# First chunk of a transformer block: x loaded in halves, normalisation and weight rounding shared between ScalarE and VectorE, product waits per half of x

### Which function is being tuned?

```python
def layernorm(x):                      # eps 1e-5, no affine part
    return (x - mean(x)) / sqrt(var(x) + eps)

q = relu(xn @ Wq.T + bq); k = relu(xn @ Wk.T + bk); v = xn @ Wv.T + bv   # xn = layernorm(x)
q_ = [q * sin, q * cos]; k_ = [k * sin, k * cos]      # 16 heads of 16
att = (q_ @ (k_.T @ v)) / max(q_ @ sum(k_), 1e-4)
x = x + layernorm(att @ Wo.T + bo)
h = layernorm(x)                       # then three layers of weights +1 and -1
h = relu(s0 * [h, -h] @ W0) * 2; h = relu(s1 * h @ W1) * 2; h = s2 * h @ W2
out = x + layernorm(h)                 # x: 2 x 4096 x 256, float32
```

### What was edited?

The load of the first x is cut in two DMAs with a semaphore each, and VectorE takes the moments of two tiles after each. ScalarE normalises tiles 0 and 1 of the first chunk, VectorE tiles 2 and 3. VectorE, not ScalarE, rounds the key and value weights (`wkv_hi`). `project_kv` of tile 0 of each of the chunks 0 to 7 starts at one low part and waits for the second one after three products.

```diff
@@ sync @@
-            sp.dma_start(xa[:].rearrange("p t e -> p (t e)"), x_c[0]).then_inc(s_xa, 16)
+            for i in range(2):
+                m = slice(2 * i * E, (2 * i + 2) * E)
+                sp.dma_start(xa[:].rearrange("p t e -> p (t e)")[:, m], x_c[0][:, m]).then_inc(s_x0[i], 16)
@@ tensor @@
-                for (lh, ll), (rh, rl) in pairs:
+                for i, ((lh, ll), (rh, rl)) in enumerate(pairs):
+                    if i == 1:
+                        second()
...
-                pe.wait_ge(s_xtl, a * KE + KE)
-                project_kv(a, 0, wide)
+                pe.wait_ge(s_xtl, a * KE + 1)
+                project_kv(a, 0, wide, lambda: pe.wait_ge(s_xtl, a * KE + KE))
@@ tensor, the same edit for chunk NB - 1 @@
@@ scalar @@
-            norm_x(0)
-            act.wait_ge(s_wkvf, 16)
-            nc.scalar.activation(wkv_hi[:], wkv_f, ACT.Copy).then_inc(s_whi, 1)
+            act.wait_ge(ln_a.s_nmr, 1)
+            for t in range(2):
+                nc.scalar.activation(xn[:, t, :], xa[:, t, :], ACT.Identity, bias=ln_a.nmr[:, t:t + 1],
+                                     scale=ln_a.rstd[:, t:t + 1]).then_inc(s_xn, 1)
@@ vector @@
-                dve.wait_ge(s_xa, a * 16 + 16)
+                dve.wait_ge(s_xa, a * 16)
...
-                dve.wait_ge(s_whi, n + 1)
+                if n == 0:
+                    dve.wait_ge(s_wkvh, 1)
+                else:
+                    dve.wait_ge(s_whi, n)
...
-            norm_x_stats(0)
+            for i in range(2):
+                dve.wait_ge(s_x0[i], 16)
+                moments(ln_a, [xa[:, t, :] for t in range(T)], (2 * i, 2 * i + 1))
+            variance(ln_a, 0)
             scale_shift(ln_a, 0)
+            dve.wait_ge(ln_a.s_nmr, 1)
+            for t in range(2, T):
+                nc.vector.tensor_scalar(xn[:, t, :], xa[:, t, :], ln_a.rstd[:, t:t + 1], ln_a.nmr[:, t:t + 1],
+                                        ALU.mult, ALU.add).then_inc(s_xn, 1)
+            dve.wait_ge(s_wkvf, 16)
+            nc.vector.tensor_copy(wkv_hi[:], wkv_f).then_inc(s_wkvh, 1)
             split_w(0)
```

More of the change, by code:

```diff
@@ L191, in build @@
         s_late = sem("late_loads")
+        s_x0 = (sem("x0_low_loaded"), sem("x0_high_loaded"))
         s_xa = sem("xa_loaded")
+        s_wkvh = sem("wkv_hi_ready")
         s_xr = sem("xr_loaded")
@@ L344, in mm, with passes @@
                 return nc.tensor.matmul(dst, lhs, rhs, start=start, stop=stop)
-            def passes(dst, pairs, acc_open=False):
+            def passes(dst, pairs, acc_open=False, second=lambda: None):
                 last = None
                 n = 0
-                for (lh, ll), (rh, rl) in pairs:
+                for i, ((lh, ll), (rh, rl)) in enumerate(pairs):
+                    if i == 1:
+                        second()
                     for u, v in ((lh, rh), (lh, rl), (ll, rh)):
@@ L368, in project_q, with project_kv @@
                                       for k in range(KE)]).then_inc(s_qp, 1)
-            def project_kv(a, t, banks):
+            def project_kv(a, t, banks, second=lambda: None):
                 if t >= len(banks):
@@ L374, in project_kv @@
                 passes(banks[t % len(banks)][:], [((xt_hi[:, k, m], xt_lo[:, k, m]), (wkv_hi[:, k, :], wkv_lo[:, k, :]))
-                                      for k in range(KE)]).then_inc(s_kvp, 1)
+                                      for k in range(KE)], second=second).then_inc(s_kvp, 1)
             def sum_kv(a, t):
```

### What did one profiled run look like?

The page is one execution under the profiler, slowest core; times in us unless marked ns, Lnnn a source line. Parts: engine busy times, 40 slices in busy tenths (PEclk is TensorE's granted clock), DMA queues, the critical chain, the costliest instruction groups (busy, mean ns, idle before and its releaser), DMA issues.

```text
span 1001.2 us, 18322 instructions
## 1 busy us (share of the span) xinstructions
PE 959.9 (96%) x6897; PEld 573.7 (57%) x6897; DVE 655.7 (65%) x1416; ACT 425.4 (42%) x837; POOL 101.8 (10%) x125
## 2 busy tenths in 40 slices
PE   9999759989999999999999999999999999999995
PEld 8777635565555656555564646464645455555543
DVE  4797858767659485765838585858585857565231
ACT  4777354444544434454433333433333343434231
POOL 1010110202001020200102020202020111101000
PEclk9999969989999999999999999999999999999998
DMA  7111010021210212111011203020211111111011
GB/s 240 43 63 62 24 64 22 23 83 24 64 43 0 84 21 84 21 48 37 10 57 20 74 11 84 13 71 29 55 41 42 42 42 42 21 42 21 22 22 21
DMA packets 16436, 45.82 MB, mean 46 GB/s; under 512 B 3472, under 2 KB 5776, under 8 KB 16400
## 3 DMA queue, kind: packets, MB, share of 16 engines
q1 hardware_dynamic: 14096, 36.95, 10.8%
q0 software_dynamic: 2304, 8.39, 5.0%
HBM read 28.56 MB, written 16.78 MB: 45 GB/s over the span
## 4 chain that ended last, share of the span: by engine, by line
PE 82%; DVE 11%; issue 3%; ACT 2%; DMA 0%; POOLq 0%; DVEq 0%; ACTq 0%
PE ffp L344 44%; PE wp L344 18%; PE yp L344 14%; PE yp L414 3%; DVE att L1042 3%; DVE att L1037 2%; PE wp L434 2%; DVE ln_stats L925 1%; DVE xt_lo L970 1%; PE acc L383 1%; DVE h_lo L920 1%; PE wp L360 1%; DVE att L1047 1%; PE wp L414 1%; ACT h_hi L736 0%
## 5 line engine op out<-in xcount | busy, mean ns | idle before, releaser
L344 PE MATMUL ffp<-h_hi,w 128*128 128x512 f16 x1024 | 388.8, 380 | 4.5 <-DVE h_lo L920 4.5
L344 PE MATMUL ffp<-h_lo,w 128*128 128x512 f16 x1024 | 388.1, 379 | 0.0
L920 DVE SCALAR_TENSOR_TENSOR h_lo<-ffp,h_hi 128x512 f16<-128x512 f32 x192 | 130.3, 681 | 213.9 <-ACT h_hi L736 213.9
L736 ACT ACTIVATE h_hi<-ffp 128x512 f16<-128x512 f32 x192 | 113.9, 593 | 275.6 <-PE ffp L344 275.6
L344 PEld LDWEIGHTS ffp<-h_hi,w 128*128 128x128 f16 x1024 | 100.0, 98 | 141.1 <-DVE h_lo L920 23.0
L344 PEld LDWEIGHTS ffp<-h_lo,w 128*128 128x128 f16 x1024 | 100.2, 98 | 111.1
L344 PE MATMUL yp<-w,h_hi 128*128 128x256 f16 x512 | 115.6, 275 | 4.5 <-DVE att L1047 4.5
L344 PE MATMUL yp<-w,h_lo 128*128 128x256 f16 x512 | 115.4, 275 | 0.0
L1042 DVE RECIPROCAL att<-att 128x512 f32<-128x512 f32 x32 | 107.2, 3351 | 0.5
L1353 POOL DMA_DIRECT2D out<-fo x16 | 14.2, 890 | 620.7 <-ACT fo L742 620.7
L720 ACT ACTIVATE v_f<-kv,pos_cols 128x264 f32<-128x264 f32 x128 | 56.7, 509 | 16.6 <-DVE kv L977 16.0
(11 more groups left out here) (161 smaller groups left out, 1446.8 us busy)
## 6 DMA issues: line engine op xcount, KB each, us to landing
xa<-x SPq DMA_DIRECT2D x16, 512.0 KB, 3.2
pos_rows<-pos_rows_in SPq DMA_DIRECT2D x16, 512.0 KB, 4.5
x1n<-x SPq DMA_DIRECT2D x16, 512.0 KB, 3.2
out<-x1n SPq DMA_DIRECT2D x16, 512.0 KB, 5.0
out<-fo POOLq DMA_DIRECT2D x16, 512.0 KB, 5.0
h_hi<-k SPq DMA_DIRECT2D x2, 512.0 KB, 6.3
qsc<-wkv_t SPq DMA_DIRECT2D x1, 512.0 KB, 5.5
h_lo<-k SPq DMA_DIRECT2D x1, 512.0 KB, 4.8
```

The lines of the kernel that those rows point to most:

```text
L344: return nc.tensor.matmul(dst, lhs, rhs, start=start, stop=stop)
L736: nc.scalar.activation(dst, hidden_bank(n)[:], ACT.Relu).then_inc(s_hh, 1)
L920: return nc.vector.scalar_tensor_tensor(out=dst, in0=src, scalar=scalar, in1=hi, op0=sign_op, op1=ALU.subtract)
```

### How long did it take before?

| | |
|---|---|
| time, median of 3 runs | 1002.13 us (1001.78 to 1002.85) |
| profiled execution, its own time | 1002.87 us |
| its span in the trace | 1001.2 us |
| TensorE busy | 959.9 us, 96% of the span |
| VectorE busy | 655.7 us, 65% |
| ScalarE busy | 425.4 us, 42% |
| GpSimd busy | 101.8 us, 10% |
| chain of waits that ended last | TensorE 82%, VectorE 11%, issue 3%, ScalarE 2% |
| granted TensorE clock, mean | 0.983 |

### Faster or slower?

Run time stayed within half a per cent, down by 0.45%.

| | before | changed |
|---|---|---|
| time, median | 1002.33 us (6 runs, 1001.50 to 1003.77) | 997.28 us (6 runs, 996.74 to 999.80) |
| ratio | | 0.9955, 95% interval 0.994 to 0.9969 |
| profiled execution, its own time | 1002.87 us | 999.80 us |
| its span in the trace | 1001.2 us | 998.1 us |
| TensorE busy | 959.9 us | 958.4 us |

The changed kernel is 5.05 us faster by the medians; the two profiled executions are 3.1 us apart. Its times spread over 3 us, and those of the kernel before over 2.3 us, so a single pair of executions says little to the tenth. Of the 3.1 us by which the spans differ, 1.5 are TensorE's busy time (959.9 to 958.4 us) and the rest is idle time.

The account below looks back on a forecast made before the run. TensorE, 96% busy, was taken as the bound, so the shift carries to the end: 3.1 us of holes, 0.1 at the start and 0.05 per chunk sum to 3.5, 1002.1 - 3.5 = 998.6 us, range 997.0 to 1000.2.

Parts of the forecast that it names:

- The holes: TensorE's idle time ahead of the first product: 0.41 us gone in each of six chunks, some 0.65 in chunk 1, 3.1 us.
- The 0.05 us for a shorter first product: Per chunk, an estimated 0.05 us from a first product no longer starting into an empty pipe (0.51 us, the third 0.39).
- the 0.65 forecast: Chunk 1, idle 1.57 us ahead of its first product: loses some 0.65 us, as the first low part is ready sooner.
- The start-up, forecast 0.1 us: First chunk: fillers and opening products run without a hole until 12.52 us, so only about 0.1 us, 0.2 at most.
- The faster pace: Chunk 0's first product lasts 0.80 us, chunk 1's 0.50; if the faster pace begins sooner, up to 1 us more.
- The rival: Next chunks' sums, biases or buffers become the new wait, VectorE nearly full; ends near 1001.8 us (within 0.2%: 0.12).
- The total: Whole kernel: 1002.1 - 3.5 = 998.6 us, range 997.0 to 1000.2; faster by over 0.2% 0.86.

### Why was the prediction right, and where it missed?

The main cause of the measured outcome is the split wait in chunks 1 to 7. TensorE stood idle ahead of every chunk until VectorE had written both low parts of the transposed x; now it begins with the first and forms three products while the second is made. With this alone put into the kernel before, the time fell from 1002.28 to 999.6 us (ratio 0.9965, interval 0.9951 to 0.9978). The start-up alone (x in halves, shared normalisation, rounding on VectorE, split wait in chunk 0) gave 1001.03 us (ratio 0.9983, interval 0.9974 to 0.9992). By the ratios 3.5 and 1.7 us make 5.2, and the whole change measured 4.5 us in the first comparison (0.9955) and 3.8 in the second (0.9962); by the medians 2.7 and 1.25 us make 3.9, against 5.05 and 3.6. Within this noise the two parts add up.

**The holes, forecast 6 x 0.41 + 0.65 = 3.1 us, plus 0.05 us a chunk.** Right in mechanism, too large per chunk. With the split wait alone, the six chunks from 1 to 7 took 2.07 us less than before, 0.35 us each, not 0.46. The holes of 0.41 to 0.47 us did not go whole: where chunk 3 begins, the product starts 0.12 us behind the end of the sums. The 0.05 us for a shorter first product did not come: it lasts 0.49 us, not 0.51. Chunk 1, where the hole was 1.57 us, gave 0.6 us (0.98 us is left in that kernel), close to the 0.65 forecast. In the traces the part is worth 2.5 to 2.7 us by chunk 7, against 3.1 + 7 x 0.05 = 3.45.

**The start-up, forecast 0.1 us (0.2 at most).** This step missed: "TensorE runs its 36 filler products until 1.25 + 7.91 = 9.16 us". The forecast took this end, and the end of the opening products at 12.52 us, for the moment at which TensorE is free, and so saw no hole up to 12.59 us. Both ends are modelled, and they hid two waits. In the kernel before ScalarE's normalisation was done at 7.02 + 2.08 = 9.10 us, and the transposes started behind it; the weight load (PEld) of the first product names a wait for VectorE's low part:

```profile
7.02 2.08 ACT L696 ACTIVATE xn<-xa,ln_a_nmr,ln_a_rstd 128x256 f32<-128x256 f32 x4 [0.44 <-DVE ln_a_nmr L952]
...
9.24 1.94 PE L360 MATMUL wp<-ident,xn 128*128 128x128 f32 x8
...
12.59 0.29 PEld L344 LDWEIGHTS ffp<-wkv_hi,xt_hi 128*128 128x128 f32 x1 [0.22 <-DVE xt_lo L970]
```

In the changed kernel the normalised x is ready at 6.57 + 1.09 = 7.66 us. Now the fillers bound the transposes, and these start at 8.96 us, before the modelled end of the fillers:

```profile
6.57 1.09 ACT L765 ACTIVATE xn<-xa,ln_a_nmr,ln_a_rstd 128x256 f32<-128x256 f32 x2 [0.44 <-DVE ln_a_nmr L959]
```

The first product started at 12.04 us instead of 12.59. Of these 0.55 us, 0.28 are those of the transposes (9.24 to 8.96), and 0.26 the split wait in chunk 0: with the full wait put back there the product started at 12.30 us. The start-up alone was 1.70 us ahead at chunk 7 of the first trace of the kernel before (90.67 against 92.37 us), but 1.0 us ahead of the second.

**The faster pace, "up to 1 us more".** The prediction named it as a possibility and left it out of the sum. Products of chunk 0 last 0.63 us at first and 0.39 later (weight loads 0.33 and 0.19 us), though the granted clock reads 1.00 throughout. That reading is no measurement: the record of the granted clock kept with each of the eight traces has its first entry, full level, within 0.1 us of the step and nothing ahead of it. Where the record does show the lower level, in the changed kernel from 138.7 to 142 us (granted clock 0.50), products of 512 columns last 0.63 us and start 0.43 us apart, as they do in chunk 0 ahead of the step:

```profile
138.77 0.63 PE L348 MATMUL ffp<-x_lo,w 128*128 128x512 f16 x1
139.19 0.63 PE L348 MATMUL ffp<-x_hi,w 128*128 128x512 f16 x1
```

So the step is TensorE's rise from 1.2 to 2.4 GHz, and the filler products on zeros, which run from 1.25 us on, brought it in none of the eight traces. It came at 17.8 and 16.0 us in the two traces of the kernel before, at 14.1 in both of the changed kernel, at 12.6 with the start-up alone. At the start of chunk 1 the first trace of the changed kernel is 2.62 and 1.85 us ahead of the two traces of the kernel before; less the earlier first product and the 0.6 us of chunk 1's hole, 1.5 and 0.6 us of this are the pace, so the 1 us named lies between them. The whole of it cannot be kept: where it came at 12.6 us, TensorE later stood 0.55 us for ScalarE's `q_all`. Behind this is a price of the change that the prediction did not name. With x normalised sooner, chunk 1's x is loaded from 7.69 us instead of 9.12, but takes 7.0 us to land in the first trace of the changed kernel, instead of 3.7, and VectorE begins chunk 1's moments at 14.70 us instead of 13.66. The row of the kernel before, and that of the changed kernel:

```profile
13.66 1.40 DVE L925 BATCH_NORM_STATS2 ln_a_stats<-xa 128x6 f32<-128x256 f32 x4
```

```profile
14.70 1.40 DVE L932 BATCH_NORM_STATS2 ln_a_stats<-xa 128x6 f32<-128x256 f32 x4 [1.25 <-DMA xa<-x]
```

They begin at 13.98 us in the second trace of the changed kernel and at 15.17 us with the start-up alone. Why the load lands so late is not shown.

What fixes the moment of the step in pace is not settled. That a short hole ahead of the first real product holds it back was tried twice: with the hole closed by one more filler the kernel before took 1002.79 us, no faster (step at 16.4 us); with the hole put back into the changed kernel the step came at 17.6 us, but the times stayed at 998.69 us. The Trainium skill, page "TensorE: Matmul & The Clock Gate", section "What's actually happening", has the moment vary from run to run, as it depends on the phase at which the kernel starts. The two traces of the kernel before agree that it varies, with 17.8 and 16.0 us; these 1.8 us are wider than the plus or minus 500 ns given there. But the three traces with the whole start-up (12.6, 14.1, 14.1) lie apart from the five others (16.0 to 17.9), so phase alone is not shown to be all of it. In those five TensorE stood idle at least once between its 36 fillers and the first real product, ahead of the transposes or of that product; in the three no such wait is to be seen. That any such hole delays the step fits all eight traces, and no run tests it by itself.

**The rival, that the next chunk's sums, biases or buffers swallow the holes.** It did not come true as stated. TensorE kept its gain through the chunks in which VectorE prepares weights: with the split wait alone, the lead grew from 0.4 us at chunk 1 to 2.5 at chunk 7. A smaller collision did: in the changed kernel's first trace the lead fell from 2.62 us at chunk 1 to 2.24 at chunk 2, since VectorE's small operations there met GpSimd's products of q and the sines (`qsc`). Two 128x4 operations took 0.97 and 1.25 us instead of 0.16, normalisation came late, and TensorE waited 0.44 us for `q_all`:

```profile
32.46 1.09 PE L366 MATMUL wp<-ident,xn 128*128 128x128 f32 x8 [0.44 <-ACT q_all L717]
```

The Trainium skill, page "SBUF — State Buffer", section "SBUF: two separate sides", gives VectorE with two SBUF inputs and GpSimd one port pair, held for a whole instruction; the trace agrees, as the long operations end at 26.26 and 27.50 us, and GpSimd's two, 2.55 us together, at about 26.2 and 27.49 us.

**The total, 998.6 us, range 997.0 to 1000.2.** The measured 997.28 us lies in the range. The median of all eleven runs of the changed kernel is 998.5 us; the start-up's under-count and the over-count per chunk partly cancelled, so the closeness of the total is in part luck and proves less than the parts. The total also had no term for what the clock does behind chunk 7. Five of the eleven executions of the changed kernel had a mean granted clock of 0.986 and took 996.74 to 997.41 us; the other six, at 0.982 to 0.984, had a median of 999.1 us. Of 50 executions of the kernel before with their clock on record, two were at 0.986 (1001.1 us), and the other 48, at 0.982 to 0.984, had a median of 1002.6 us. So at like clock the change is worth 3.5 us at 0.982 to 0.984 and about 4.2 at 0.986, and four of the six executions behind the 997.28 us were at 0.986. With the start-up alone one of 11 was at 0.986, with the split wait alone none of 5, and with the whole change but the full wait put back in chunk 0 three of 6. Why the two parts together reach it more often is not shown. For the spread of about 3 us in each kernel the traces show two sources: the moment of the first step in pace, and what TensorE spends at its lower level behind chunk 7. Two executions of the changed kernel had mean granted clocks of 0.74 and 0.83 from 110 to 150 us, and 909.4 and 907.3 us left after the start of chunk 7.

### What carries over to other kernels?

Where the operand of a product is finished in pieces by another engine, put the wait for the second piece behind the products that need only the first: this paid 0.35 us at each of six chunks on average and 0.6 us at one; in each of them other TensorE work ended before the second piece was done. The end of a row of TensorE products is modelled: the next product can start before it, as at 8.96 us against 9.16, so it does not show that TensorE had no hole. Look at the weight loads and at what was ready when. A load that is issued sooner can land later (issued at 7.69 us instead of 9.12, landed at about 14.7 instead of 12.8), so follow an early start to the next chunk's data. For gains of some tenths of a per cent, take two traces of each kernel before a difference at one place is believed, and compare times at like granted clock.

### What did the runs show of the hardware?

TensorE's pace in the first 18 us differs between executions of one kernel by up to 1.8 us in its moment (16.0 and 17.8 us), while the granted clock is shown as 1.00. It is the rise from the lower level to the full one, with which the clock's record begins; the durations show it: products of 512 columns 0.63 and 0.39 us, weight loads 0.33 and 0.19 us. How long the engine stays at the lower level later on (1.2 GHz, granted clock 0.5 of full speed) is not fixed either: the changed kernel spent about 7 us less at the lower one between 110 and 150 us in one execution than in another. And a VectorE operation on 128x4 elements with two SBUF inputs lasted 1.25 us, ending with the GpSimd operation beside it, while four moments operations with one input took 1.39 us partly beside GpSimd (from 23.91 us on, GpSimd from 24.44) and 1.40 us in chunk 3 (from 45.77 us on), with no GpSimd operation beside them.
